# Late expert tiles split into three kinds instead of two, with the last segments' row scatters at every third tile

## The chip, the cores and the metric

One core of one Trainium2 chip runs the whole kernel. The time is device microseconds of one execution, and the number compared is the median of several runs. Engines go by their names in the profile: PE (matrix multiply; PEld is its weight load), DVE (vector), ACT (activation), POOL (GpSimd) and SP (the queue that issues most DMA transfers). L401 is line 401 of the kernel's file.

## The reference, cut to what matters

```
x = L0_attn_x                                  # (4, 1024, 128)
h = layernorm(x) * (1 + ca) + sa
x = x + ga * attn(h)                           # gated selective scan, state 16, width 256
h = layernorm(x) * (1 + cb) + sb
x = x + gb * moe(h)

def moe(h):                                    # 4096 tokens, 8 experts of 352, top 2
    probs = softmax(x @ router_w.T)
    top_w, top_idx = top_k(probs, 2)
    g, u = gate_w[e] @ x, up_w[e] @ x          # for the two chosen experts e
    y = sum_e w_te * down_w[e] @ (silu(g) * u)
```

## The kernel before

The 4096 tokens are eight segments of 512 (two for each of four batches). In a first stage the scan runs over the segments in order, 16 states each, and the steps of routing are spread into numbered gaps of that loop: 32 gaps make one window, and a segment's routing happens two windows after its scan. When the scan ends, segments 6 and 7 (the fourth batch) are not routed yet, and their gaps go on "beside" the tiles of the second stage: tile t takes gaps 2t and 2t+1 counted from gap 7 of window 8, for t up to 22.

The second stage is the mixture of experts over 71 tiles of 128 rows. Every routed row (token, expert) has been scattered by an indirect DMA of POOL into its expert's region of the table `token_rows` in memory; a tile is 128 consecutive rows of one region. Two small tables, `tile_row` and `expert`, say where each tile begins and which expert it takes. `full_table` fills the first 41 entries (FULL_TILES) while the scan still runs, with tiles that rows of segments 0 to 5 fill alone. `rest_table` fills the other 30 in gaps 9 to 19 of window 9, which lie beside tiles 17 to 22, when all eight segments are counted. It knows two kinds of tile for each expert (KINDS = 16): those that early rows reach without filling them, and those with late rows alone. Its wide intermediate lies in PSUM (bank FT).

For each tile k the engines do the following in their own order:

- SP: `load(k)` (L401) fetches the tile's rows as soon as tile k-4 has been transposed. Four buffers rotate.
- PE, `tile(k)`: transpose the rows of tile k+1, then `gate_up(k)` (12 matmuls), then `down(k-1)` (6 matmuls).
- ACT: copy the weights of tile k+1 (L1049), silu of tile k (L1059).
- DVE, `tile(k)`: copy the transposed rows of tile k+1 (`turned`, L1464), scale the output of tile k-2 (L1482), multiply silu by the up product of tile k (L1487). Ahead of that it does the gaps that lie beside tile k.
- POOL, iteration t: perhaps one of the 16 row scatters of a late segment (L460), then the scatter of tile t's output rows into `results` (L567).

Segment 6's scatters come in POOL's iterations 1, 3, ..., 15 and segment 7's in 19, 21, ..., 33. SP waits ahead of load 41 until the rest table and the scatters of both late segments have landed (L418 to L420). After load 63 (MIX_LOADS) SP waits until the outputs of the first 55 tiles (OLD_TILES) are written (L414), and then alternates one load of a tile with one 512 KB load of an early segment's results (`load_results`, L408), six in all. The last two segments' results are loaded when all 71 tiles have been written, and PE adds each segment's two results by transposing them into PSUM (`combine`).

Of the kernel before, what the change touches and what calls it, by code (L numbers as in the profile page):

```python
# [7 lines left out]
ALU = mybir.AluOpType  # L8
ACT = mybir.ActivationFunctionType
AX = mybir.AxisListType  # L10
ds = bass.ds

P = 128
BATCH, SEQ, HID = 4, 1024, 128
# [4 lines left out]
BANK = 512  # L19
# [15 lines left out]
REGION = NTOK  # L35
SPARE_TILES = EXPERTS - 1
FULL_TILES = EARLY * SEQ * TOPK // P - SPARE_TILES
OLD_TILES = EARLY * SEQ * TOPK // P + SPARE_TILES
TILES = NTOK * TOPK // P + SPARE_TILES
REST_TILES = TILES - FULL_TILES  # L40
SHARED_TILES, LAST_TILES = FULL_TILES, REST_TILES
KINDS = 2 * EXPERTS
MIX_LOADS = 63
ROW = HID + 8
TAIL_GAP, TAIL_TILES = 7, 23

# [21 lines left out]
def adaln_kernel(nc, xT_d, w1_d, w2_d, wo_d, xproj_d, dtw_d, alog_d, conv_d, cols_d, bo_d, router_d,  # L68
# [5 lines left out]
    with ctx:  # L74
# [3 lines left out]
        def sem(name):  # L78
            return ctx.enter_context(nc.semaphore(name))
# [94 lines left out]
        expert = sb("expert", [P, TILES], int32)  # L174
        tile_step = sb("tile_step", [P, REST_TILES])

        ring_all = ring[:, :, :, :].rearrange("p r a t -> p (r a t)")
        wmod = ring_all[:, 0:6 * P].rearrange("p (k m) -> p k m", k=6)
        w1 = ring_all[:, 2 * BANK:2 * BANK + MLP]
# [88 lines left out]
                             "o_filled", "o_read"))  # L268
        given = [sem(f"given{k}") for k in range(XS_SLOTS)]
        places_read = sem("places_read")  # L270
        results_loaded = [sem(f"results_loaded{k}") for k in range(GATH_SLOTS // CS)]
        mt_filled, mt_read, stored = (sem(n) for n in ("mt_filled", "mt_read", "stored"))

# [1 line left out]
        FRONT = 10  # L275
        SETUP = 15
        TABLE_GAP = 9
        TABLE_STEPS = ((0, 1, 5, 7, 11, 12, 13, 14, 15, 16, 17, 18), (0, 1, 3, 6, 10, 11, 12, 14, 16, 17, 18, 19))
        GROUP_STEPS = tuple(steps[-1] for steps in TABLE_STEPS)
        MOD_STEPS = 26  # L280
        CONSTS = 9
        PLACE_STEPS = 4
        ROUTE_STEPS = 16
        block = ctx.enter_context(nc.Block())

# [3 lines left out]
        def writes(b):  # L289

            return 16 * b * TOPK * CS
# [26 lines left out]
        def _(sp):  # L318
# [84 lines left out]
            def load_results(h):  # L403

                at = h % (GATH_SLOTS // CS)
                wait(sp, mt_filled, h - GATH_SLOTS // CS + 1)
                first = h * TOPK * BANK
                sp.dma_start(gath[:, at * CS:(at + 1) * CS, :, :].rearrange("p c j h -> p (c j h)"),  # L408
                             results[first:first + TOPK * BANK, :].rearrange("(p r) h -> p (r h)", p=P)
                             ).then_inc(results_loaded[at], 16)  # L410

            def results_given(tiles):
                for k in range(XS_SLOTS):
                    sp.wait_ge(given[k], 16 * len(range(k, tiles, XS_SLOTS)))  # L414

            for t in range(TILES):
                if t == FULL_TILES:
                    sp.wait_ge(group[1], GROUP_STEPS[1])  # L418
                    for g in range(SEG):
                        sp.wait_ge(written[g], writes(BATCH))  # L420
                load(t)
                if t == MIX_LOADS:
                    results_given(OLD_TILES)
                    sp.wait_ge(summed, STEPS * HALVES)
                if 0 <= t - MIX_LOADS < EARLY_SEGS:
                    load_results(t - MIX_LOADS)
            results_given(TILES)
            for h in range(EARLY_SEGS, SEGS):
                load_results(h)
# [2 lines left out]
        def _(pool):  # L432
# [121 lines left out]
                gap_work(2 * n + 1, s)  # L554

            for t in range(TILES):
                for f, first, step in ((EARLY_SEGS, 1, 2), (EARLY_SEGS + 1, 19, 2)):
                    i, rest = divmod(t - first, step)
                    if rest == 0 and 0 <= i < TOPK * CS:
                        if i == 0:  # L560
                            scatter_ready(f)
                        scatter(f, i // TOPK, i % TOPK)
                if t == 5:
                    tail_refine(SEGS - 1)
                pool.wait_ge(places_read, 2 * (t + 1))
                pool.wait_ge(o_read, t + 1)
                nc.gpsimd.indirect_dma_start(results,  # L567
                                             bass.IndirectOffsetOnAxis(ap=result_at[:, t % (2 * XS_SLOTS):t % (2 * XS_SLOTS) + 1],
                                                                       axis=0),
                                             ob[:, t % XS_SLOTS, :], None).then_inc(given[t % XS_SLOTS], 16)  # L570
# [499 lines left out]
        def _(dve):  # L1070
# [161 lines left out]
            def full_table(gap, wide, narrow):  # L1232
# [7 lines left out]
                count, whole, ends = (narrow[:, k * EXPERTS:(k + 1) * EXPERTS] for k in range(3))  # L1240
                left = fills[:, 0, :]
                per_tile = narrow[:, 3 * EXPERTS:3 * EXPERTS + tiles]
                done, touched = first_k[:, 0:EXPERTS], first_k[:, EXPERTS:]
                if gap == 9:
                    dve.wait_ge(read["prefix"], EARLY_SEGS)
                    then(V.tensor_tensor(count, starts[:, :], region_f[:, 0:EXPERTS], ALU.subtract))
# [9 lines left out]
                if gap == 12:  # L1256
                    then(V.tensor_tensor(ends, firsts[:, :], whole, ALU.add))
                    then(V.tensor_scalar(left, firsts[:, :], -1.0, float(FULL_TILES), ALU.mult, ALU.add), True)
                    then(V.scalar_tensor_tensor(done, left, 0.0, whole, ALU.max, ALU.min), True)
                    then(V.scalar_tensor_tensor(number[:, 0:EXPERTS], done, -1.0, touched, ALU.mult, ALU.add))  # L1260
                if gap == 13:
                    then(V.scalar_tensor_tensor(totals[:, 0:EXPERTS], whole, float(-P), region_1[:, :], ALU.mult, ALU.add))
                if gap == 14:
# [11 lines left out]
                if gap == 19:  # L1275
                    then(V.tensor_tensor(tile_row[:, 0:tiles], tile_128[:, 0:tiles], per_tile, ALU.add))

            def rest_table(gap, wide):

                then = counted(1, gap)  # L1280
                most, tiles = NTOK // P, REST_TILES
# [3 lines left out]
                pt = wide[:, 0:tiles * KINDS].rearrange("p (k e) -> p k e", e=KINDS)  # L1285
                per_tile = wide[:, tiles * KINDS:tiles * KINDS + tiles]
                count, ceil = fills[:, 0, :], fills[:, 1, :]
                touched = first_k[:, EXPERTS:]
                late_ = slice(FULL_TILES, TILES)
                if gap == 9:  # L1290
                    dve.wait_ge(read["prefix"], SEGS)
                    dve.wait_ge(group[0], GROUP_STEPS[0])
                    then(V.tensor_tensor(count, starts[:, :], region_f[:, 0:EXPERTS], ALU.subtract))
# [2 lines left out]
                                         tile_128[:, 0:most].unsqueeze(1).to_broadcast(per_expert), ALU.is_gt), True)  # L1296
                    then(V.reduce_sum(ceil, over, AX.X))
                if gap == 11:
                    then(V.tensor_tensor(number[:, EXPERTS:], ceil, touched, ALU.subtract), True)
                    then(V.tensor_tensor(pairs, before[:, :, :],  # L1300
                                         number[:, :].unsqueeze(1).to_broadcast([P, KINDS, KINDS]), ALU.mult), True)
                    then(V.reduce_sum(nth[:, :], pairs, AX.X))
# [12 lines left out]
                    then(V.reduce_sum(per_tile, pt, AX.X), True)  # L1315
                    then(V.tensor_scalar(tile_step[:, :], per_tile, float(KINDS - 1), None, ALU.min))
                if gap == 16:
                    then(V.tensor_scalar(per_tile, tile_step[:, :], float(EXPERTS), float(-EXPERTS), ALU.is_ge, ALU.mult), True)
                    then(V.tensor_tensor(expert[:, late_], tile_step[:, :], per_tile, ALU.add))
                if gap == 17:  # L1320
                    then(V.tensor_tensor(pt, pt, totals[:, :].unsqueeze(1).to_broadcast(per_tile_), ALU.mult))
                if gap == 18:
# [4 lines left out]
            def gap_work(gap, window):  # L1327
                front_, inner_, tail_ = places(gap, window)
                call = routed(window)
                if 0 <= window - 2 < SEGS:  # L1330
                    routing(gap, window - 2)
                if call is not None and gap == 8:
                    positions(call, FA if window < SEGS else FT)
                if window == SEGS - 1 and TABLE_GAP <= gap < TABLE_GAP + 11:
                    full_table(gap, FA, FB)
                if window == SEGS + 1 and TABLE_GAP <= gap < TABLE_GAP + 11:
                    rest_table(gap, FT)
                if tail_ is not None:
                    tail(gap, tail_)
                if inner_ is not None:  # L1340
                    project(gap, inner_)
                if front_ is not None:
                    front(gap, front_)
# [25 lines left out]
            V.tensor_copy(aside[:, :], aside_i[:, :]).then_inc(mod_step, 1)  # L1369
            dve.wait_ge(mod_filled, 1)  # L1370
            V.tensor_copy(mod[:, :, :], bank(4)[:, 0:6 * BATCH].rearrange("p (k b) -> p k b", k=6)).then_inc(mod_step, 1)
            dve.wait_ge(mod_step, 14)

            gates = mod[:, 2:6:3, :]
            V.tensor_scalar(modt[:, :, :], gates, -1.0, 0.25, ALU.mult, ALU.max).then_inc(mod_step, 1)
            dve.wait_ge(mod_step, 15)
            V.tensor_tensor(modt[:, :, :], modt[:, :, :], gates, ALU.max).then_inc(mod_step, 1)
            V.tensor_scalar(mod[:, 1:5:3, :], mod[:, 1:5:3, :], 1.0, None, ALU.add).then_inc(mod_step, 1)
            dve.wait_ge(mod_step, 17)
            V.tensor_scalar(gates, gates, 0.0, 2.0, ALU.is_ge, ALU.mult).then_inc(mod_step, 1)  # L1380
            dve.wait_ge(mod_step, 18)
            V.scalar_tensor_tensor(gates, gates, -1.0, modt[:, :, :], ALU.add, ALU.mult).then_inc(mod_step, 1)
            dve.wait_ge(mod_step, 19)
            V.tensor_scalar(gabo[:, :], mod[:, 2, :], bo[:, 0:1], None, ALU.mult).then_inc(mod_step, 1)
            V.tensor_scalar(gaquarter[:, :], mod[:, 2, :], 0.25, None, ALU.mult).then_inc(mod_step, 1)

# [148 lines left out]
```

## Time and profile before

| | us |
|---|---|
| three runs | 730.37, 725.88, 730.21 |
| median | 730.21 |
| profiled execution | 726.8 |
| its span, from the first to the last instruction | 725.1 |
| PE busy | 619.8 (85%) |
| DVE, ACT, POOL busy | 554.7, 546.8, 542.9 |

The span is that of the profiled execution; its own time is 1.7 us longer. Times below count from the span's start. The scan stage lasts until about 533 us, the tiles until about 707 us, and the rest is the combination of results.

### The profile page before, as it was taken

What the parts mean: (1) busy time and instruction counts of PE and PEld (TensorE: products, weight loads), DVE (VectorE), ACT (ScalarE), POOL (GpSimd) and SP (SyncE); (2) the same over time, 40 slices, a digit from 0 to 9 for tenths busy, and PEclk for the clock granted to TensorE, in tenths of its full rate; (3) what the DMA queues carried; (4) which work ended last, traced back from release to release, by engine and by line L of the source; (5) the groups of instructions that cost most, each with busy time, mean ns of one, the idle gap of its engine ahead of it and who ended that gap; (6) DMA issues with size and microseconds to landing.
All of it is one profiled execution on the core that took longest, in us unless ns stands there. A gap on an engine that the chain in (4) does not pass through costs nothing.

```text
span 725.1 us, 14493 instructions
## 1 busy us (share of the span) xinstructions
PE 619.8 (85%) x4435; PEld 515.6 (71%) x4435; DVE 554.7 (77%) x1170; ACT 546.8 (75%) x1024; POOL 542.9 (75%) x519
## 2 busy tenths in 40 slices
PE   3888889989979987987898897678869899999995
PEld 3445766867747766775676776567658889999994
DVE  4357688899897988988898898889974477555553
ACT  3269989979996997998799799597925755666650
POOL 3147989989899899999989999997953556744441
PEclk9999999999999999999999999899989999999997
DMA  7030445455633553433553344367601122222545
GB/s 228 2 117 2 118 118 139 108 142 162 215 100 101 155 143 103 114 98 101 137 148 101 101 116 123 108 169 174 167 24 47 57 63 81 85 65 64 155 137 186
DMA packets 65196, 82.93 MB, mean 114 GB/s; under 512 B 6960, under 2 KB 55152, under 8 KB 61024
## 3 DMA queue, kind: packets, MB, share of 16 engines
q1 hardware_dynamic: 59648, 70.78, 35.6%
q0 software_dynamic: 4320, 9.12, 3.7%
q10 hardware_dynamic: 1152, 2.10, 0.8%
q8 instruction: 38, 0.62, 0.4%
q14 instruction: 38, 0.31, 0.1%
HBM read 52.19 MB, written 29.78 MB: 113 GB/s over the span
## 4 chain that ended last, share of the span: by engine, by line
PE 41%; ACT 35%; issue 10%; DVE 8%; POOL 4%; DMA 2%; ACTq 0%; SPq 0%; DVEq 0%; POOLq 0%
PE psum L575 26%; PE psum L579 15%; ACT S L992 13%; ACT dA L1000 11%; POOL ring L550 2%; DVE ring L1353 2%; POOL S L530 1%; ACT L1000 1%; ACT L931 1%; ACT xn L896 1%; ACT soft L924 1%; ACT soft L931 1%; ACT soft L923 1%; ACT hT L878 1%; ACT u L901 1%
## 5 line engine op out<-in xcount | busy, mean ns | idle before, releaser
L550 POOL TENSOR_TENSOR ring<-ring,Cb 128x1024 f32<-128x1024 f32 x128 | 302.9, 2368 | 15.0 <-DVE ring L1353 9.6
L579 PEld LDWEIGHTS psum<-ident,S 128*128 128x128 f32 x1024 | 119.6, 143 | 133.0 <-issue 88.6
L579 PE MATMUL psum<-ident,S 128*128 128x128 f32 x1024 | 160.5, 280 | 61.1 <-issue 30.1
L992 ACT ACTIVATE S<-duT,BT 128x256 f32<-128x256 f32 x384 | 166.5, 501 | 29.0 <-DVE duT L1096 24.1
L1000 ACT ACTIVATE dA<-delta,A 128x512 f32<-128x512 f32 x256 | 178.5, 716 | 9.6 <-DVE ring L1353 9.5
L579 PE MATMUL psum<-ident,ring 128*128 128x128 f32 x1088 | 160.3, 279 | 5.0 <-DMA ring<-results 4.3
L1353 DVE TENSOR_TENSOR_SCAN ring<-dA,psum 128x512 f32<-128x512 f32 x128 | 150.5, 1207 | 11.4 <-PE psum L579 8.0
L1353 DVE TENSOR_TENSOR_SCAN ring<-dA,state,psum 128x512 f32<-128x512 f32 x128 | 157.9, 1266 | 1.4 <-PE psum L579 1.0
L579 PEld LDWEIGHTS psum<-ident,ring 128*128 128x128 f32 x1088 | 129.9, 144 | 6.1 <-DMA ring<-results 4.9
L567 POOL DMA_INDIRECT results<-xn,result_at x71 | 69.2, 974 | 82.1 <-DVE xn L1482 59.1
L575 PE MATMUL psum<-uT,S 128*128 128x128 f32 x852 | 109.1, 279 | 3.2 <-DVE uT L1464 2.7
L575 PEld LDWEIGHTS psum<-uT,S 128*128 128x128 f32 x852 | 103.0, 195 | 4.1 <-issue 4.1
L1049 ACT COPY S<-gateup_w 128x736 f32 x71 | 57.0, 805 | 50.5 <-PE psum L575 49.2
L530 POOL TENSOR_TENSOR S<-duT,BT 128x256 f32<-128x256 f32 x112 | 75.7, 677 | 5.6 <-DVE duT L1096 4.6
L460 POOL DMA_INDIRECT token_rows<-h2r,pos x64 | 65.0, 1016 | 17.6 <-issue 9.0
L1487 DVE TENSOR_TENSOR S<-S,psum 128x384 f32<-128x384 f32 x71 | 39.3, 553 | 49.0 <-ACT S L1059 45.6
L575 PE MATMUL psum<-hT,w1c 128*128 128x512 f32 x128 | 66.1, 616 | 2.1 <-ACT hT L878 2.1
L575 PE MATMUL psum<-soft,S 128*128 (+1 forms) x426 | 59.5, 276 | 2.0 <-DVE S L1487 1.9
L575 PEld LDWEIGHTS psum<-soft,S 128*128 128x128 f32 (+1 forms) x426 | 53.2, 192 | 2.8 <-issue 2.8
L1059 ACT ACTIVATE S<-psum 128x384 f32<-128x384 f32 x71 | 34.9, 491 | 23.5 <-PE psum L575 22.7
L496 POOL TENSOR_SCALAR xT<-xT,gabo 128x1024 f32<-128x1024 f32 x4 | 11.5, 2871 | 33.6 <-PE psum L579 25.1
L1464 DVE COPY uT<-psum 128x128 f32<-128x128 f32 x71 | 20.6, 290 | 13.4 <-PE psum L579 13.1
(226 smaller groups left out, 751.8 us busy)
## 6 DMA issues: line engine op xcount, KB each, us to landing
Cb<-c_rows SPq DMA_DIRECT2D x32, 1024.0 KB, 6.0
token_rows<-zeros SPq DMA_DIRECT2D x64, 272.0 KB, 7.1
uT<-token_rows SPq DMA_DIRECT2D x71, 68.0 KB
ring<-results SPq DMA_DIRECT2D x8, 512.0 KB, 5.0
xT<-in_xT SPq DMA_DIRECT2D x4, 512.0 KB, 5.5
out_T<-xT ACTq DMA_DIRECT2D x8, 256.0 KB, 2.3
stage<-in_xT SPq DMA_DIRECT2D x6, 256.0 KB, 7.8
gateup_w<-in_gate SPq DMA_DIRECT2D x1, 1408.0 KB, 9.8
```

What stands on the lines that cost most here:

```text
L460: nc.gpsimd.indirect_dma_start(token_rows, bass.IndirectOffsetOnAxis(ap=pos[:, j, g * CS + c:g * CS + c + 1], axis=0), h2r[:, j, g * CS + ...
L530: nc.gpsimd.tensor_tensor(S[:, k % S_SLOTS, CS - own:, :], duT[:, s % 2, CS - own:, :], BT[:, s % 2, CS - own:, n:n + 1].to_broadcast([P, ...
L550: nc.gpsimd.tensor_tensor(ring[:, k % RING], ring[:, k % RING], Cb[:, group_ % 2, own, :].unsqueeze(1).to_broadcast([P, HALVES, BANK]), AL ...
L567: nc.gpsimd.indirect_dma_start(results, bass.IndirectOffsetOnAxis(ap=result_at[:, t % (2 * XS_SLOTS):t % (2 * XS_SLOTS) + 1], axis=0), ob[ ...
L575: return nc.tensor.matmul(out, lhsT, rhs, start=start, stop=stop)
L579: return nc.tensor.matmul(out, block_in, ident[at, at], is_transpose=True, start=start, stop=True, skip_group_check=True)
L992: nc.scalar.activation(S[:, k % S_SLOTS, c, :], duT[:, s % 2, c, :], ACT.Identity, scale=BT[:, s % 2, c, n:n + 1]).then_inc(scaled_act, 1)
L1000: nc.scalar.activation(dA[:, (k * HALVES + a) % DA_SLOTS, :], delta[:, s % 2, a, :], ACT.Exp, scale=A[:, a, n:n + 1]).then_inc(da_ready, 1)
L1049: nc.scalar.copy(both_w[:, par % 2, :], gateup_w[:, ds(e * 2 * INTER, INTER + NIN * P)]).then_inc(weights_copied, 1)
L1059: nc.scalar.activation(silu[:, par % 2, :], PG(par)[:, 0:NIN * P], ACT.Silu).then_inc(silu_ready, 1)
L1353: V.tensor_tensor_scan(ring[:, k % RING, a, :], dA[:, (k * HALVES + a) % DA_SLOTS, :], db(k, a), state[:, n, a:a + 1] if s % SEG else 0.0, ...
L1487: V.tensor_tensor(innerT[:, par % 2, :], silu[:, par % 2, :], PU(par)[:, 0:NIN * P], ALU.mult).then_inc(inner_ready, 1)
```

## The change

The late tiles get three kinds for each expert (KINDS = 24): tiles that rows of segments 0 to 6 fill, tiles that early rows reach but segments 0 to 6 don't fill, and the rest. The first kind comes first, so that tiles 41 to 48 (up to the new MID_TILES = 49) hold no row of segment 7. SP waits for segment 6's scatters ahead of load 41, and for segment 7's ahead of load 49. OLD_TILES becomes 63 and MIX_LOADS 68, and the three `load_results` for which no tile load is left follow directly. The scatters of segment 6 move to POOL's iterations 1, 4, ..., 22 and those of segment 7 to 24, 27, ..., 45. A new function `whole_tiles`, six dependent DVE instructions in gap 9 of window 8 (beside tile 1), counts the tiles that segment 6 fills. `rest_table` works with 24 kinds, has one instruction more in gap 16, and keeps its wide intermediate in SBUF (`dA_all`, free since the scan's end) instead of PSUM. One instruction leaves `full_table`, one joins the setup.

```
-OLD_TILES = EARLY * SEQ * TOPK // P + SPARE_TILES
+MID_TILES = (EARLY * SEQ + BANK) * TOPK // P - SPARE_TILES
+OLD_TILES = (EARLY * SEQ + BANK) * TOPK // P + SPARE_TILES
-KINDS = 2 * EXPERTS
-MIX_LOADS = 63
+KINDS = 3 * EXPERTS
+MIX_LOADS = 68
...
             for t in range(TILES):
                 if t == FULL_TILES:
                     sp.wait_ge(group[1], GROUP_STEPS[1])
-                    for g in range(SEG):
-                        sp.wait_ge(written[g], writes(BATCH))
+                    sp.wait_ge(written[0], writes(BATCH))
+                if t == MID_TILES:
+                    sp.wait_ge(written[1], writes(BATCH))
                 load(t)
...
+            for h in range(TILES - MIX_LOADS, EARLY_SEGS):
+                load_results(h)
             results_given(TILES)
...
             for t in range(TILES):
-                for f, first, step in ((EARLY_SEGS, 1, 2), (EARLY_SEGS + 1, 19, 2)):
+                for f, first, step in ((EARLY_SEGS, 1, 3), (EARLY_SEGS + 1, 24, 3)):
...
+            def whole_tiles(wide):
+                s = [0]
+                def then(ins):
+                    ins.then_inc(whole_step, 1)
+                    s[0] += 1
+                    dve.wait_ge(whole_step, s[0])
+                most = (EARLY_SEGS + 1) * BANK // P
+                per_expert = [P, EXPERTS, most]
+                over = wide[:, 0:EXPERTS * most].rearrange("p (e k) -> p e k", e=EXPERTS)
+                done, whole, reached = (first_k[:, k * EXPERTS:(k + 1) * EXPERTS] for k in range(3))
+                dve.wait_ge(read["prefix"], EARLY_SEGS + 1)
+                dve.wait_ge(group[0], GROUP_STEPS[0])
+                then(V.tensor_tensor(fills[:, 0, :], starts[:, :], region_f[:, 0:EXPERTS], ALU.subtract))
+                then(V.tensor_tensor(over, fills[:, 0, :].unsqueeze(2).to_broadcast(per_expert),
+                                     tile_127[:, 0:most].unsqueeze(1).to_broadcast(per_expert), ALU.is_gt))
+                then(V.reduce_sum(whole, over, AX.X))
+                then(V.tensor_tensor(number[:, 0:EXPERTS], whole, done, ALU.subtract))
+                then(V.tensor_tensor(reached, reached, whole, ALU.max))
+                then(V.tensor_tensor(number[:, EXPERTS:2 * EXPERTS], reached, whole, ALU.subtract))
...
+                if window == SEGS and gap == TABLE_GAP:
+                    whole_tiles(dA_all)
                 if window == SEGS + 1 and TABLE_GAP <= gap < TABLE_GAP + 11:
-                    rest_table(gap, FT)
+                    rest_table(gap, dA_all)
```

## Rows read from the trace of the kernel before

**Rows 1.** The page: busy time of each engine, and PE's busy tenths in 40 slices.
```profile
PE 619.8 (85%) x4435; PEld 515.6 (71%) x4435; DVE 554.7 (77%) x1170; ACT 546.8 (75%) x1024; POOL 542.9 (75%) x519
...
PE   3888889989979987987898897678869899999995
```

**Rows 2.** Stretches: length, busy PE, PEld, DVE, ACT, POOL, then granted clock.
```profile
543.81:546.58 2.77, 2.77 (x13) 2.77 (x14) 0.42 (x3) 0.12 (x1) 0.00 (x0) 0.50 0.11 28
597.00:657.00 60.00, 60.00 (x540) 60.00 (x539) 37.83 (x154) 36.22 (x57) 36.42 (x38) 1.00 0.26 76
```

**Rows 3.** Chain of waits, end of the span: start, length, what.
```profile
709.25 2.80 DMA results<-xn,result_at
...
712.17 5.73 DMA ring<-results
```

**Rows 4.** Timeline beside tiles 0 and 1: start, length, instruction, idle before.
```profile
542.61 0.55 DVE L1487 TENSOR_TENSOR S<-S,psum 128x384 f32<-128x384 f32 x1
543.07 0.68 DVE L1126 SCALAR_TENSOR_TENSOR yg<-gate,psum 128x512 f32<-128x512 f32 x1
...
543.81 1.12 PE L579 MATMUL psum<-ident,ysb 128*128 128x128 f32 x4 [1.57 <-DVE yg L1126]
```

**Rows 5.** Timeline of DVE beside tiles 18 to 21, steps of the rest table.
```profile
594.06 0.16 DVE L1299 TENSOR_TENSOR number<-fills,first_k 128x8 f32<-128x8 f32 x1
594.26 0.43 DVE L1300 TENSOR_TENSOR psum<-before,number 128x256 f32<-128x256 f32 x1
594.72 0.42 DVE L1302 TENSOR_REDUCE nth<-psum 128x16 f32<-128x256 f32 x1
...
597.15 0.67 DVE L1312 TENSOR_TENSOR psum<-tile_f,last_k 128x480 f32<-128x480 f32 x1
...
602.34 0.28 DVE L1464 COPY uT<-psum 128x128 f32<-128x128 f32 x1
```

**Rows 6.** Timeline of PE: the transposes of tiles 23 and 49.
```profile
602.78 0.29 PE L579 MATMUL psum<-ident,uT 128*128 128x128 f32 x1
...
658.00 0.27 PE L579 MATMUL psum<-ident,uT 128*128 128x128 f32 x1
```

**Rows 7.** Timeline of POOL: beside the table; segment 7's last scatter; output 44.
```profile
597.32 1.31 POOL L567 DMA_INDIRECT results<-xn,result_at  x1 [1.34 <-DVE xn L1482]
...
631.32 0.96 POOL L460 DMA_INDIRECT token_rows<-h2r,pos  x1 [0.30 <-issue]
...
655.50 0.97 POOL L567 DMA_INDIRECT results<-xn,result_at  x1 [1.16 <-DVE xn L1482]
```

**Rows 8.** SP's wait ahead of load 41, its issue, then queue packets, MB, share (635.4 to 636.0).
```profile
SPq L420 <- DMA token_rows<-h2r,pos: 1.9, 1, 1.9
...
634.49 0.34 SPq L401 DMA_DIRECT2D uT<-token_rows  x1
...
q1 hardware_dynamic: 144, 0.07, 45.0%
```

**Rows 9.** Timeline near the end: load 68, output 62, transposes of tiles 69 and 70.
```profile
690.76 0.34 SPq L401 DMA_DIRECT2D uT<-token_rows  x1
...
693.68 0.97 POOL L567 DMA_INDIRECT results<-xn,result_at  x1 [1.15 <-DVE xn L1482]
...
700.42 0.28 PE L579 MATMUL psum<-ident,uT 128*128 128x128 f32 x1
...
702.54 0.28 PE L579 MATMUL psum<-ident,uT 128*128 128x128 f32 x1
```

**Rows 10.** All transfers of line L408: from issue to landing.
```profile
DMA to landing us min/median/max: 3.6/5.0/7.3
```

**Rows 11.** Timeline around tile 8's normalisation.
```profile
566.00 0.55 DVE L1487 TENSOR_TENSOR S<-S,psum 128x384 f32<-128x384 f32 x1
...
566.25 0.20 POOL L488 TENSOR_TENSOR trs<-trs 128x4 f32<-128x4 f32 x1
566.49 1.37 DVE L1076 TENSOR_SCALAR xn<-psum,tstat,trs 128x128 f32<-128x128 f32 x4
```

## The prediction before the run

> **What bounds the kernel now.** I read the page first. PE is busy for 619.8 of 725.1 us; of its digits in 40 slices, those from slice 33 on (580 us and later) are nines, but for the last [rows 1]. The stretches say it exactly: from 597 to 657 us, which holds all of segment 7's scatters, PE is busy for 60.00 of 60.00 us at clock 1.00, DVE for 37.83 and POOL for 36.42 [rows 2]. A tile takes 2.12 us (transposes of two neighbours at 700.42 and 702.54 [rows 9]). So PE sets the pace, and POOL, which the change unloads, does not. The reader is to see that there is no idle time on PE in the stretch whose scatters are moved: whatever the change eases there can't show. The chain of waits ends with the last tile's outputs (2.80 us to land), the load of segment 6's results (5.73 us) and PE's last transposes; the change leaves these alone [rows 3]. So the change is worth what it does to PE at five places.
>
> **1. Gap 9 of window 8: six new instructions.** Beside tile 1 DVE multiplies the gate into the first half of y (L1126) at 543.07, right behind L1487 with no idle time; PE waits 1.57 us for exactly that [rows 4]. `whole_tiles` is put ahead of L1126 in DVE's order, and each of its six instructions waits for the one before. Four are 8 wide: 0.16 us, and 0.20 from start to start [rows 5]. Two run over 8 x 28 = 224 elements. 256 elements take 0.43 and 0.46 from start to start, 480 take 0.67, so an element costs (0.67 - 0.43)/224 = 1.07 ns [rows 5] and 224 elements about 0.43 from start to start. Sum 4 x 0.20 + 2 x 0.43 = 1.66 us. PE has nothing else to do there, so all of it lies on the path: **+1.7 us** (1.5 to 1.8).
>
> **2. The rest table with 24 kinds.** The two instructions on pairs grow from 256 to 576 elements, +0.34 us each; the four over 30 tiles from 480 to 720, +0.26 each; gap 16 has one more, +0.22. Sum 0.68 + 1.04 + 0.22 = 1.94 us, spread over tiles 18 to 21. Is it covered? DVE works there without a break: the copy for tile 22 ends at 602.62, and PE's transpose of tile 23, which waits for it, starts at 602.78 [rows 5, 6], about the 0.16 us that a semaphore takes. PE has no slack left at that point, so I count all: **+1.9 us** (1.4 to 2.1; the low end if PE's order still hides a half microsecond).
> The scratch moves from PSUM to SBUF, and more instructions read two SBUF operands while POOL issues scatters. One row shows such an overlap: POOL's scatter at 597.32 took 1.31 us against 0.97 beside the 480-element comparison [rows 5, 7]. POOL then idles over a microsecond ahead of each scatter (1.34 [rows 7]), so +0.34 there costs nothing. The Trainium skill (SBUF — State Buffer, Who interferes with whom) says that a vector instruction with two SBUF inputs contends with a GpSimd instruction that reads SBUF, and that the loser blocks until the other ends. By that rule DVE could be the one that waits; that is the fourth rival, and the row shows POOL stretched and not DVE.
>
> **3. The new wait ahead of load 49.** This is the largest term. Segment 7's last scatter is now in POOL's iteration 45, behind the scatter of output 44, which starts at 655.50 because DVE releases it then, whatever POOL's load [rows 7]. It takes 0.97, and the next scatter starts 0.30 behind: 656.77. To land it needs what its counterpart needed. That one started at 631.32, and SP waited for it for 1.9 us from the end of load 40's issue (631.71), so until 633.6: 2.3 us [rows 7, 8]. So 659.07. SP issued load 41 at 634.49, 0.89 behind the release [rows 8]: load 49 at 659.96. Its 144 packets pass between 635.4 and 636.0, up to 1.5 us from the issue [rows 8]: 661.5. PE wants to transpose tile 49 at 658.00 [rows 6], and since that stands ahead of tile 48's matmuls in its order, everything behind it waits: **+3.5 us** (3.2 to 4.2). In the kernel before, the same wait held load 41, issued at 634.49 for a transpose due at 658.00 - 8 x 2.12 = 641.0, and PE lost nothing. Loads 50 to 52 queue behind load 49 on SP, but have 2.12 us more for each.
>
> **4. PE's clock after that stall.** After the waits around 541 to 544 us the granted clock was 0.50 of full speed (1.2 GHz) for the whole stretch 543.81 to 546.58 [rows 2]: 2.77 us of work, half of it lost. Nearest to a stall of 3.5 us with PE idle ahead of dense matmuls is this row: **+1.4 us** (0 if the clock holds, up to 1.7). In place 1 the clock is low already, and I count nothing there.
>
> **5. The end of the tiles.** SP issues load 68 at 690.76 and now waits for output 62, whose scatter starts at 693.68 [rows 9]; with 2.80 us to land [rows 3], until 696.5. Queued behind that wait are loads 69 and 70 and all six loads of results. Load 69 follows one load of results, 0.3 + 0.9 us later at about 697.7, load 70 at about 699.2 behind a second. PE wants these tiles at 700.42 and 702.54 [rows 9]. Alone a tile's load takes 1.5 us, and there would be no loss; if it has to wait for the 512 KB ahead of it, 3.6 to 5.0 us from issue to landing [rows 10], tile 70 comes at 699 + 4.7 = 703.7 at worst and the loss is 1 to 2 us. I take **+0.5 us** (0 to 3). The later loads of results have until PE's combination comes to them, behind the last tile.
> The Trainium skill (DMA: Bandwidth & Descriptors, Queues, rings and completion order) has each DMA engine consume one queue's descriptors in ring order. By that sentence alone the upper value would hold; no row here shows a tile's load that was needed right behind a load of results.
>
> **Without cost.** One DVE instruction less in the scan stage (0.2 us, beside ACT's longer work), one more in the setup, and segment 6's scatters up to iteration 22: load 41 still comes long after. POOL's iteration 5 no longer holds a scatter ahead of the refinement of the last segment's statistics, whose last step ended at 566.45, 0.04 ahead of the normalisation on DVE; but DVE had L1487 until 566.55 as well [rows 11], so nothing is won.
>
> **Sum.** 1.7 + 1.9 + 3.5 + 1.4 + 0.5 = 9.0 us on the profiled execution: 726.8 + 9.0 = 735.8. That execution lies 3.4 us under the median of the runs shown (730.21), and by the median it would be 739.2. The four executions shown scatter over 4.5 us, so I take a value between, **738 us**.
>
> **Rivals.**
> - *The stall at tile 49 is hidden.* If PE is late anyway, or the last scatter lands about 3.5 us earlier than I count, only places 1 and 2 stay: +3.6 to +4, about 732 to 734. For it: in the kernel before the same wait cost nothing. Against: POOL can't scatter ahead of output 44. 0.14.
> - *The end is worse.* Loads 69 and 70 each wait for loads of results ahead of them, and the outputs of the last tiles land late among those 3 MB: 3 to 5 us at place 5 instead of 0.5, +12 to +14, about 741 to 743. 0.14.
> - *Faster.* The one place where a moved scatter stands in the chain is iteration 5. If L1487 there comes earlier than I think, because it is not ACT that sets it, the refinement without the 1.27 us of a scatter ahead of it brings normalisation, and everything behind, forward by up to 1.3 us: 726.8 - 1.3 = 725.5. It decides only if L1487 ends before about 565.2 and if places 1 to 3 find cover. Against: L1487 ends at 566.55 [rows 11]. 0.04.
> - *DVE blocked by POOL.* If each of the five long two-input instructions (224, 256, 576, 720, 720 elements) waits for one scatter of 0.97, +4.9 on top: about 743. By the rule cited in place 2; the row of 1.31 us speaks for the other loser. 0.05.
>
> **How the numbers follow.** The forecast has 0.63. The terms' low ends sum to 6.1, from the lowest run 732; the high ends to 12.8, from the median 743. With the first rival and most of the second the range is 731 to 744. A measurement of this kernel tells about 1% (7 us) from no change. The forecast of +9.0 us is 1.2%, so about three quarters of its 0.63 lie beyond that bound; with the second and fourth rivals, slower by over 1% has 0.64. The first rival and the rest give 0.33 within 1%, the third most of 0.03 for faster.
>
> **What would show it.** In the changed profile: the wait of PE for `yg` beside tile 1 near 3.2 us; DVE without a break beside tiles 18 to 22, and PE waiting there for the copy L1464; one wait of PE for the DMA of `token_rows` of 3 to 4 us at tile 49, then a stretch at clock 0.50; SP's wait for the scatters near 9 us. A PE without idle time around tile 49 makes the prediction wrong in its main term, and a PE that waits for `token_rows` once more at tile 69 or 70 makes it too low.

## The result, and the profile after

The changed kernel takes 737.83 us (median; 736.26 to 740.22), beside 730.27 for the kernel before in the same comparison: ratio 1.0112, interval 1.0092 to 1.0133. The ratio is worked out from the single runs and isn't the quotient of the two medians: by the medians the change costs 7.6 us, by the ratio 8.2 (6.7 to 9.7). The forecast was 738 us. The profiled execution took 737.51 us with a span of 735.8.

The page, with the rows that answer to [rows 1]:

```profile
span 735.8 us, 14502 instructions
...
PE 621.9 (85%) x4435; PEld 517.3 (70%) x4435; DVE 558.1 (76%) x1177; ACT 547.0 (74%) x1024; POOL 544.3 (74%) x519
...
PE   3888789989878988987897996868778899998995
```

PE has 2.1 us more of busy time and the span 10.7 us more: what came in is mostly idle PE, and the 8 in the middle of the nines at the end is one place of it.

Where it came in, by PE's instructions. Each column is the time between two starts in the timeline (the first of gate_up(0), the transposes of the tiles named) and the last one to the end of the span; us.

| profiled execution of | gate_up(0) to 2 | 2 to 17 | 17 to 24 | 24 to 48 | 48 to 49 | 49 to 70 | 70 to end |
|---|---|---|---|---|---|---|---|
| kernel before | 11.21 | 44.78 | 15.47 | 50.91 | 2.12 | 44.54 | 22.54 |
| changed kernel | 14.07 | 45.52 | 17.34 | 50.90 | 5.70 | 44.61 | 23.34 |
| difference | +2.86 | +0.74 | +1.87 | -0.01 | +3.58 | +0.07 | +0.80 |
| prediction's place | 1 | none | 2 | none | 3 | 4, 5 | 5 |

These sum to 9.9; another 0.8 lies ahead of the tiles. By medians the change costs 7.6, so the pair of profiles overstates it by 3.1. Of that surplus some 1.9 is in the first two columns, beyond the 1.7 of the new instructions, in stretches at half clock (below).

**Place 1.** DVE beside tile 1, and PE behind it (start, length, instruction, idle before and its releaser):

```profile
545.08 0.16 DVE L1300 TENSOR_TENSOR fills<-starts,region_f 128x8 f32<-128x8 f32 x1
545.27 0.39 DVE L1301 TENSOR_TENSOR dA<-fills,tile 128x224 f32<-128x224 f32 x1
545.70 0.39 DVE L1303 TENSOR_REDUCE first_k<-dA 128x8 f32<-128x224 f32 x1
...
546.73 0.69 DVE L1133 SCALAR_TENSOR_TENSOR yg<-gate,psum 128x512 f32<-128x512 f32 x1
547.47 1.11 PE L586 MATMUL psum<-ident,ysb 128*128 128x128 f32 x4 [3.22 <-DVE yg L1133]
```

From the first of the six instructions to `yg` 1.65 us pass, all of it idle time of PE: its wait is 3.22 where it was 1.57 [rows 4]. Two stretches of the changed kernel show what else grew there (length; busy time of PE, PEld, DVE, ACT, POOL; granted clock of PE):

```profile
534.30:540.30 6.00, 6.00 (x31) 6.00 (x32) 1.98 (x1) 1.29 (x2) 1.95 (x1) 0.56 0.05 14
...
546.73:553.30 6.57, 5.80 (x24) 5.38 (x25) 2.25 (x6) 1.29 (x2) 0.00 (x0) 0.50 0.04 11
```

In the first 6 us of the tiles, ahead of anything that the change adds, the mean clock is 0.56 (0.76 in the kernel before), and behind the wait it is at half speed (1.2 GHz) for 6.57 us where it was for 2.77 [rows 2].

**Place 2.** DVE's long steps of the table, and PE's transposes beside them:

```profile
598.43 0.76 DVE L1333 TENSOR_TENSOR dA<-before,number 128x576 f32<-128x576 f32 x1
...
602.01 0.91 DVE L1345 TENSOR_TENSOR dA<-tile_f,last_k 128x720 f32<-128x720 f32 x1
...
604.81 0.39 DVE L1349 TENSOR_SCALAR tile_step<-dA 128x30 f32<-128x30 f32 x1
...
601.17 0.30 PE L586 MATMUL psum<-ident,uT 128*128 128x128 f32 x1 [0.72 <-DVE uT L1500]
...
606.22 0.30 PE L586 MATMUL psum<-ident,uT 128*128 128x128 f32 x1 [0.55 <-DVE uT L1500]
...
609.02 0.30 PE L586 MATMUL psum<-ident,uT 128*128 128x128 f32 x1 [0.43 <-DVE uT L1500]
```

576 elements take 0.76 and 720 take 0.91, which is 1.04 ns an element, beside 1.07 from [rows 5]. PE, which lost 0.6 us there in the kernel before (15.47 for seven tiles of 2.12), now waits tile after tile for DVE's copy.

**Place 3.** POOL's last scatters, SP's load and PE at tile 49:

```profile
661.75 0.96 POOL L574 DMA_INDIRECT results<-xn,result_at  x1 [1.16 <-DVE xn L1518]
663.02 0.97 POOL L467 DMA_INDIRECT token_rows<-h2r,pos  x1 [0.30 <-issue]
...
666.08 2.61 SPq L405 DMA_DIRECT2D uT<-token_rows  x3
...
667.83 0.33 PE L586 MATMUL psum<-ident,uT 128*128 128x128 f32 x1 [3.42 <-DMA uT<-token_rows]
```

and SP's wait for the scatter (engine, line, what for: total, times, longest), then PE's stretch behind the stall:

```profile
SPq L402 <- DMA token_rows<-h2r,pos: 10.4, 1, 10.4
```
```profile
667.83:671.00 3.17, 3.17 (x28) 3.17 (x29) 1.90 (x9) 1.29 (x2) 0.97 (x1) 1.00 0.25 66
```

The last scatter starts 0.31 behind the output's, the load is issued 3.06 later, and PE has it 1.75 after that. PE's idle time of 3.42 us is the largest single wait that the change added. Behind it the clock is 1.00: it did not fall here.

**Place 5.** The wait of PE for the last load of results, which is 4.3 us in the kernel before (it follows the chain's 5.73 [rows 3]):

```profile
PE psum L586 <- DMA ring<-results: 4.9, 1, 4.9
```

### The profile page after: what moved, and what is told of

The parts are those of the page before. It is cut to its first block, busy times and chain, and to the rows that moved or that the text cites. A ratio compares the mean times of both kernels' runs of the same rounds, so it can differ in the third digit from the quotient of the medians.

```text
span 735.8 us, 14502 instructions
## 1 busy us (share of the span) xinstructions
PE 621.9 (85%) x4435; PEld 517.3 (70%) x4435; DVE 558.1 (76%) x1177; ACT 547.0 (74%) x1024; POOL 544.3 (74%) x519
## 4 chain that ended last, share of the span: by engine, by line
PE 44%; ACT 36%; issue 8%; DVE 8%; DMA 2%; POOL 1%; SPq 0%; ACTq 0%; DVEq 0%; POOLq 0%
PE psum L582 27%; PE psum L586 16%; ACT S L999 14%; ACT dA L1007 11%; DVE ring L1389 2%; ACT xn L903 1%; DMA ring<-results 1%; ACT soft L931 1%; ACT soft L930 1%; ACT L1007 1%; ACT u L908 1%; ACT hT L885 1%; PE psum L747 1%; ACT L938 1%; DVE duT L1103 1%
## 5 line engine op out<-in xcount | busy, mean ns | idle before, releaser
L582 PE MATMUL psum<-hT,w1c 128*128 128x512 f32 x128 | 67.7, 630 | 2.1 <-ACT hT L885 2.1
```

The source lines that it names most:

```text
L582: return nc.tensor.matmul(out, lhsT, rhs, start=start, stop=stop)
```

## The experiments

Each of the first five takes one of the changed kernel's places away or makes it worse; the next two work on the kernel before.

**Scatters at every second tile again** (places 3 and 4; the rest of the change stays):

```
-                for f, first, step in ((EARLY_SEGS, 1, 3), (EARLY_SEGS + 1, 24, 3)):
+                for f, first, step in ((EARLY_SEGS, 1, 2), (EARLY_SEGS + 1, 19, 2)):
```

> The changed kernel with the row scatters of both late segments at every second tile again (iterations 1 to 15 and 19 to 33), so that segment 7's last one lands long before load 49. If the late scatter is what PE waits for at tile 49: that wait (3.42 us in the changed kernel's profile) is gone, about 3.6 us less than the changed kernel, some 734 us, 1.006 of the kernel before; the waits beside tile 1 (3.2 us for yg) and for the copies beside tiles 18 to 21 stay. If scatters at every second tile crowd POOL and the wait only moves to another place (the rival): less than 1 us gained, about 737.

Measured: 732.81 us, ratio 1.0038 (1.0019 to 1.0057). Tile 48 to 49 takes 2.12 again, 49 to 70 takes 44.54. That is 5.0 us less than the changed kernel, give or take 2.0 by the two intervals. It is more than the 3.58 of the stall; the other 1.4, which the profiled execution of the changed kernel doesn't show, lies within that uncertainty.

**One iteration later** (place 3 made worse by 2.12 us):

```
-                for f, first, step in ((EARLY_SEGS, 1, 3), (EARLY_SEGS + 1, 24, 3)):
+                for f, first, step in ((EARLY_SEGS, 1, 3), (EARLY_SEGS + 1, 25, 3)):
```

> The changed kernel with segment 7's scatters one iteration later (25, 28, ..., 46). If PE's wait at tile 49 is set by the output scatter that stands ahead of the last row scatter in POOL's order, one iteration costs one tile: the wait grows from 3.4 by 2.12 to 5.5 us and the time by 2 to 3 us (PE's clock is then low behind it more often), about 740.2 us, 1.013 to 1.016. If the wait comes from the transfers themselves (crowded DMA queues, a slow load of the tile; the rival): it does not follow the iteration by a tile's length, and the time changes by less than 1 us.

Measured: 740.95 us, 1.0161 (1.0143 to 1.0178), at the upper end of what was expected. PE's wait grew with the scatter, and this time the clock fell behind it:

```profile
PE psum L586 <- DMA uT<-token_rows: 5.7, 1, 5.7
```
```profile
669.40:672.80 3.40, 2.76 (x13) 2.76 (x14) 0.68 (x4) 0.49 (x1) 0.81 (x1) 0.50 0.25 57
```

So the iteration of the last scatter sets the stall: one tile of 2.12 later, the wait is 2.3 us longer, and tile 48 to 49 takes 2.2 more (7.94).

**The six instructions elsewhere** (place 1): they go to tiles 10 to 12, two a tile, between the output scaling and the silu product of DVE.

```
+            WHOLE_AT = {10: (0, 2), 11: (2, 4), 12: (4, 6)}
...
             def tile(k, par, rnd):
...
+                between(k)
                 if k < TILES:
                     dve.wait_ge(silu_ready, k + 1)
...
-                if window == SEGS and gap == TABLE_GAP:
-                    whole_tiles(dA_all)
```

> The changed kernel with the six new counting instructions taken out of gap 9 (ahead of yg, beside tile 1) and put two each into tiles 10, 11 and 12, where DVE waits for silu. If they cost because they stand ahead of yg: PE's wait for yg falls from 3.2 to 1.6 us and the low clock behind it is shorter, together 1.7 to 2.4 us less, about 735.5 us, 1.007 to 1.009. If DVE's work as such is the cost, wherever it stands (the rival): the wait comes back at tiles 10 to 12 and the time stays at 737 to 738.

Measured: 736.38 us, 1.0086 (1.0053 to 1.0118). PE's wait for `yg` is 1.57 again:

```profile
547.17 0.66 PE L586 MATMUL psum<-ident,ysb 128*128 128x128 f32 x4 [1.57 <-DVE yg L1133]
...
665.56:671.00 5.44, 5.44 (x26) 5.44 (x27) 1.91 (x9) 1.29 (x2) 0.96 (x1) 0.50 0.24 63
```

The second row is PE from the end of the stall at tile 49 on, which is 3.5 us in this kernel too: here the clock was at 0.50 for 5.44 us, and 49 to 70 took 47.18 in place of 44.61.

**The rest table spread** (place 2): its 20 steps go to tiles 17 to 28, one to four a tile, in the same place of DVE's order.

```
+            REST_AT = (0, 2, 4, 5, 6, 10, 11, 12, 13, 17, 18, 19, 20)
...
+                between(k)
...
-                if window == SEGS + 1 and TABLE_GAP <= gap < TABLE_GAP + 11:
-                    rest_table(gap, dA_all)
```

> The changed kernel with the twenty steps of the rest table spread over tiles 17 to 28, in DVE's place between the scaling of an output and the product with silu, in place of two gaps per tile beside tiles 17 to 22. If the 24 kinds cost because DVE fell behind PE in four tiles: PE's waits for the copy of transposed rows (2.3 us) are gone, 1.8 to 2.3 us less, about 735.7 us, 1.007 to 1.008. If what costs is the contention of SBUF operands with POOL's scatters (the rival): the steps take as long in the new places, PE still waits, and less than 0.7 us is gained.

Measured: 736.16 us, 1.0077 (1.0049 to 1.0105). Tile 17 to 24 takes 14.88, which is seven tiles of 2.12: PE waits for the table no more. Two stretches of it, the first 6 us of the tiles and PE behind the stall at tile 49:

```profile
534.67:540.67 6.00, 6.00 (x42) 6.00 (x42) 2.33 (x2) 1.30 (x2) 1.96 (x1) 0.75 0.05 14
...
667.40:670.80 3.40, 3.40 (x18) 3.40 (x18) 1.23 (x5) 1.03 (x3) 0.96 (x1) 0.51 0.31 81
```

**All three at once:**

> The three edits of the other kernels of this job together: scatters at every second tile, counting at tiles 10 to 12, the table at tiles 17 to 28. What stays of the change is the order of the late tiles, 24 kinds, and the later loads of results. If the three waits of PE are the whole loss: 3.6 + 2.0 + 2.0 = 7.6 us less than the changed kernel, 729.5 to 730.5 us, 0.999 to 1.001 of the kernel before. If the later wait for results and the six loads at the end carry a part (the rival): 1 to 3 us stay, 1.002 to 1.004.

Measured: 728.84 us, 0.9979 (0.9959 to 0.9998), 9.0 us less than the changed kernel by the medians and 9.7 by the ratios. Singly the three gave 5.0, 1.45 and 1.67, sum 8.1, and by the ratios 9.9. They add, as near as these intervals can tell (each gain is known to 2 or 3 us), and no other cost of that size is left in the change.

**The kernel before with its table spread:**

> The kernel before (16 kinds, none of the change) with its rest table spread over tiles 17 to 28 as in the run with the table spread. In the kernel before, PE lost about 0.5 us to the table beside tiles 18 and 19. By the account of occupancy: 0.5 to 0.6 us less than the kernel before, 0.999, and the stretch from tile 17's to tile 24's transpose 14.9 instead of 15.47 us. If spreading had other merits that made the run with all three edits faster than the kernel before (the rival): 1 us or more, 0.998 or less.

Measured: 729.73 us, 0.9998 (0.9983 to 1.0013). Tile 17 to 24 took 14.88 instead of 15.47, as in the other, but 0.6 us can't be told from no change in the time.

**A better kernel?** The late gaps are paired in another way: gaps 8 and 9 beside tile 0, 10 and 11 beside tile 1, instead of 7 and 8, 9 and 10. ScalarE's two steps for the last segment's statistics then stand in one pair. The first version has the spread table as well, and GpSimd's refinement of these statistics in iteration 4 instead of 5, ahead of one scatter.

```
+FIRST_BESIDE = 8
...
-            for gap in range(TAIL_GAP):
+            for gap in range(FIRST_BESIDE):
...
-                gap = TAIL_GAP + i
+                gap = FIRST_BESIDE + i
...
-                if t == 5:
+                if t == 4:
                     tail_refine(SEGS - 1)
```

> The same kernel as the one before it in this job, and the late gaps begin with gap 8 at tile 0 instead of gap 7, so that the gaps with the logarithm (18) and the exponential (19) of the last segment lie beside the same tile and ACT loads one table less, and the first half of yg comes ahead of tile 0's product on DVE; the refinement moves to POOL's iteration 4. If the waits of PE beside tiles 0 to 8 (1.57 us for yg, 0.7, 0.5, 0.9 and 1.4 us around ACT's table loads) are paid on the path like the changed kernel's: 1.3 to 3.5 us less than the kernel before, 0.995 to 0.998. If ACT has the time anyway (the rival): 0.999 as without it.

Measured: 723.42 us, 0.9912 (0.9894 to 0.993): 6.3 us gained where 1.3 to 3.5 were expected. So its parts were run by themselves, the pairing first; beside it ran the changed kernel with all three repairs, the pairing and the moved refinement:

> The kernel before with one edit: the late gaps start with gap 8 beside tile 0, so that gaps 8 and 9, 10 and 11 and so on share their tiles in other pairs; the rest table stays in three tiles, and the refinement on GpSimd stays in iteration 5. If the pairing carries the whole gain of the kernel that also spread the table and moved the refinement (ratio 0.9912), 0.990 to 0.993 (about 724 us), with three table loads of ScalarE in a row where the kernel before has four, and the wait of PE for yg under 1 us instead of 1.57. If the moved refinement carries a part, 0.994 to 0.997 (726 to 728 us), and the normalisation of tile 8 comes no earlier behind the gate-and-up of tile 0 than in the kernel before. If the profile's segments are all there is, one table load of 1.28 us and 1.0 us of the yg wait, 0.997.

> The changed kernel with all three of its prices taken away (scatters at every second tile, the six new instructions and the rest table in the place on VectorE beside tiles 10 to 12 and 17 to 28), and besides the other pairing of the late gaps and the refinement in iteration 4. If the gains add, the 728.84 us of the kernel without the pairing lose what the pairing gave the kernel before (6.3 us), and it takes 722 to 723 us, ratio 0.989 to 0.991, the same as the kernel before with that pairing: then the split into three parts is worth nothing by itself. If the split frees GpSimd time that the pairing can use, it is under 0.988 (721 us). If the six instructions or the table stand in the way of the pairing, over 0.993 (725 us).

Measured: pairing alone 728.69 us, 0.9992 (0.9967 to 1.0016), by its median none of the three cases expected; the repaired changed kernel 724.51 us, 0.994 (0.9919 to 0.9961), less of a gain than expected if the gains added (0.989 to 0.991). Why pairing alone gives nothing stands in its timeline at the normalisation of tile 8:

```profile
564.56 0.97 POOL L461 DMA_INDIRECT token_rows<-h2r,pos  x1 [0.30 <-issue]
...
566.75 0.20 POOL L489 TENSOR_TENSOR trs<-trs 128x4 f32<-128x4 f32 x1
...
566.98 1.36 DVE L1077 TENSOR_SCALAR xn<-psum,tstat,trs 128x128 f32<-128x128 f32 x4 [3.95 <-POOL trs L489]
...
568.40 0.66 PE L580 MATMUL psum<-ident,xn 128*128 128x128 f32 x4 [3.27 <-DVE xn L1077]
```

DVE is ready 3.95 us earlier and waits for the refinement, which on POOL stands behind the output scatter of iteration 4 and the row scatter of iteration 5 (the first row). The last two runs move the refinement by itself, and with the pairing (the table as it was):

> The kernel before with the refinement of the last segment's statistics in GpSimd's iteration 4 instead of 5, ahead of one scatter, and nothing else. In the profile before, the refinement ends 0.04 us ahead of the normalisation of tile 8 and VectorE is busy with L1487 until then as well, so VectorE sets that point and the move gives nothing: 0.998 to 1.002, 729 to 731 us. If the refinement is what sets it (the third rival of the prediction), up to 1.3 us earlier: 0.998 or below, and the gain of the kernel with spread table, other pairs and moved refinement (0.9912) is the refinement's own.

> The kernel before with the other pairing of the late gaps and the refinement in iteration 4, and the rest table left in three tiles. Pairing alone gave 0.9992, with a wait of 3.95 us of VectorE for the refinement ahead of the normalisation of tile 8. If the two belong together (pairing brings the normalisation forward, the refinement has to come forward with it), 0.991 to 0.994 (723.5 to 725.5 us), that wait gone, and the 0.6 us of the spread table missing from the kernel that had it as well. If the table was needed too, 0.997 or more.

Measured: the refinement alone 729.22 us, 0.999 (0.9969 to 1.0012); with the pairing 724.10 us, 0.9919 (0.989 to 0.9948). With both, the same point in the timeline:

```profile
561.71 0.20 POOL L489 TENSOR_TENSOR trs<-trs 128x4 f32<-128x4 f32 x1
...
563.11 1.36 DVE L1077 TENSOR_SCALAR xn<-psum,tstat,trs 128x128 f32<-128x128 f32 x4
...
565.13 0.60 PE L580 MATMUL psum<-ident,xn 128*128 128x128 f32 x4
```

The normalisation comes 3.87 us earlier than with pairing alone, neither DVE nor PE waits for it, and the kernel is 6 us faster than the kernel before and 13.7 faster than the changed one. What the pairing itself gives stands on ScalarE, ahead of that point: its changes of tables, in the kernel before and then in this one,

```profile
556.53 1.28 ACT L941 ACT_TABLE_LOAD   x1
...
559.08 1.28 ACT L1059 ACT_TABLE_LOAD   x1
...
560.88 1.28 ACT L944 ACT_TABLE_LOAD   x1
...
563.10 1.28 ACT L1059 ACT_TABLE_LOAD   x1
```
```profile
555.91 1.28 ACT L942 ACT_TABLE_LOAD   x1
...
557.52 1.28 ACT L945 ACT_TABLE_LOAD   x1
...
559.73 1.28 ACT L1060 ACT_TABLE_LOAD   x1
```

are three instead of four, since the two steps no longer have a silu (L1059) between them, and the last is 3.37 us earlier. That these loads are what brings DVE's L1487 forward is read from the order of the rows; no run changes them by themselves. Neither half alone can be told from no change (0.9992 and 0.999, each known to 0.0025). No gain of the split shows on top: repaired, with the pairing and the moved refinement, it stands at 0.994, its interval overlapping with that of 0.9919. Whether its own instructions cost a microsecond or two there stays open.

## Why the prediction was right, point by point

**What bounds the kernel** held. From tile 24 to 48, where the moved scatters ease POOL, PE took 50.90 us before and after.

**Place 1** was sized rightly: 1.65 us measured by the timeline, 1.7 predicted. The column of the table shows +2.86, but four profiles separate the clock from it. From the start of gate_up(0) to `yg`, in us:

| clock of the first 6 us | without the six instructions | with them | difference |
|---|---|---|---|
| 0.76, 0.75 | 9.56 (kernel before) | 11.27 (changed, table spread) | 1.71 |
| 0.57, 0.56 | 10.69 (kernel before, table spread) | 12.43 (changed) | 1.74 |

The slower start costs 1.1 us with and without them, so it is the execution's and not the change's. The timed gain of taking the six away (1.45 us by medians, 1.9 by the ratios) agrees with 1.7, but is known only to 2.8 us. That nothing is to be counted for the clock in this place was a choice, and the profiles speak against it. The first two columns together take 59.6 to 59.8 us in all four profiles with the six instructions beside tile 1 (the changed kernel, scatters at every second tile, one iteration later, table spread). In five without them there, and with the gaps paired as before, they take 56.0 to 56.2 four times and 58.8 once. That is 3.1 us on average, 1.4 more than was counted. The times can't decide it, so whether a term of about a microsecond is missing here stays open.

**Place 2** was right in size (+1.87, predicted +1.9) and in cause: spreading the same steps took it back, to 14.88.

**Place 3** was right: +3.58 measured, +3.5 predicted, and each link is there: the scatter 0.31 behind the output's, 3.06 to the load's issue (2.3 and 0.89 were counted), 1.75 to the transpose (1.5 counted). Two runs show that the scatter's iteration is the cause: scatters at every second tile took the stall away, an iteration later made it longer by as much. SP waited 10.4 us, near the 9 forecast.

**Place 4**, +1.4, was right on average and wrong as a certainty. The stall of 3.4 to 3.5 us at tile 49 left the clock at 1.00 in the changed kernel's profile, and at 0.50 in the next two profiles with the same stall (the six instructions elsewhere, the table spread), where tiles 49 to 70 took 2.6 and 2.1 us longer (0.2 of the latter is one more wait for a load). The mean of the three is 1.6. The prediction said "then a stretch at clock 0.50", and its own range of 0 to 1.7 was too narrow at the top by a microsecond. The timed 5.0 us of stall and clock together, less 3.58, gives 1.4 as well, but is known only to 2.0.

**Place 5**, +0.5, did not show at the tiles of the changed kernel: 49 to 70 grew by 0.07 us, so loads 69 and 70 came in time. In three later profiles that keep this end, PE did wait for such a load: 0.24 us at tile 69 (table spread), 0.17 at tile 70 (all three at once) and 0.41 at tile 69 (repaired, with the pairing). From the last of these, SP's issue of load 69 and PE's transpose of tile 69:

```profile
693.85 0.34 SPq L406 DMA_DIRECT2D uT<-token_rows  x1
...
697.66 0.33 PE L587 MATMUL psum<-ident,uT 128*128 128x128 f32 x1 [0.41 <-DMA uT<-token_rows]
```

Behind a load of results the tile's load reached PE 3.6 to 4.1 us after its issue in these three, where load 49 took 1.75. So the slower of the prediction's two cases is the one that held there, and the price stayed small because SP issued these loads nearly early enough. The wait for the last load of results grew from 4.3 to 4.9 us, but the last column lies between 22.2 and 23.3 in kernels with scatters at every second tile as well (22.20 in the first experiment, 23.30 with all three), so that 0.6 isn't the change's for certain. The term was too large by most of its 0.5.

**The number.** The terms sum to +9.0, which is 735.8 from the profiled execution and 739.2 from the median; 738 was a value chosen between the two. That it came within 0.2 us of the median is luck. What the working itself can claim is that +9.0 lies inside the measured 6.7 to 9.7, with a term too large at place 5 and perhaps one missing at place 1.

**The rivals.** The stall was not hidden, and the end was not worse. Faster by POOL's iteration 5: the refinement moved forward by itself gave 0.999. In its profile it ends at 565.28, and the normalisation still starts at 567.97, without idle time behind DVE's L1487, which waited 2.87 us for ScalarE shortly before: L1487 sets that point, as the prediction had it. It was worth something only when the pairing brought L1487 forward: this is the very condition that the prediction gave for this rival (it decides if L1487 comes earlier), and the changed kernel doesn't meet it. DVE blocked by POOL: the long instructions took 0.76 and 0.91, what their elements cost. In the changed kernel they came first; in the first experiment L1333 came second and took 0.76 as well (below). The one instruction of DVE that was longer beside a scatter cost 0.2 us.

## What to carry to other kernels

A wait that covers a whole stage can be split so that its first part comes sooner, but what its second part waits for must not be put later by the same change: here the last scatter came 12 iterations later and the load that needs it only 8 tiles later. Compute from the trace when the last producer can land and compare it with when the consumer is due; the difference was the largest term, to a tenth of a microsecond. Ask first what the wait costs: here PE lost nothing to it before, and with its three costs repaired the split stands at 0.9979, hardly a gain. And where two engines' work meets at one instruction, moving either alone may give nothing, as it did here; read after each step which of them had its result last.

## What the runs showed of the hardware

**An indirect DMA's issue on POOL was held up by a DVE instruction with two SBUF operands, and didn't hold one up.** Four of POOL's scatters beside the table took longer than 0.97 us. Three of them, and one that didn't:

```profile
598.62 1.40 POOL L574 DMA_INDIRECT results<-xn,result_at  x1 [0.97 <-DVE xn L1518]
...
602.17 1.58 POOL L574 DMA_INDIRECT results<-xn,result_at  x1 [0.89 <-DVE xn L1518]
604.26 0.96 POOL L574 DMA_INDIRECT results<-xn,result_at  x1 [0.51 <-issue]
607.21 1.36 POOL L574 DMA_INDIRECT results<-xn,result_at  x1 [1.99 <-DVE xn L1518]
```

The three start inside L1333, L1345 (both above) and L1355, which read two SBUF operands and still had 0.57, 0.75 and 0.53 us to run. They took 0.43, 0.61 and 0.39 too long: each time the rest of DVE's instruction less 0.14. The price fell on POOL, which idles ahead of each scatter, and so on nobody. The Trainium skill (SBUF — State Buffer, Who interferes with whom) calls the ports that the two engines share an exclusive lock, which the one who issues first has for the whole instruction while the other blocks. These rows agree for the case that DVE comes first. The other order doesn't agree: in the first experiment L1333 started 0.48 us into a scatter and took 0.76, as long as it takes without one:

```profile
597.69 0.95 POOL L467 DMA_INDIRECT token_rows<-h2r,pos  x1 [0.30 <-DVE xn L1518]
...
598.17 0.76 DVE L1333 TENSOR_TENSOR dA<-before,number 128x576 f32<-128x576 f32 x1
```

One instruction of DVE was longer beside a scatter. L1349 (30 wide, one SBUF operand) started in the middle of the scatter at 604.26, took 0.39 us where its neighbour of the same size, L1351, took 0.18, and ended at 605.20, when the scatter ended at 605.22. Three of the experiments show it at 0.38 to 0.39 too. Why this one waits and L1333 doesn't, no run shows.

**The same stall, and two clocks behind it.** Behind 3.42 us of idle PE at tile 49 the clock was 1.00, behind 3.52 and 3.5 it was 0.50 and 0.51, in kernels whose work is the same there. A single profile can't price what a stall does to the clock. Nor could the profiled pair here, which differs by 10.7 us of span where the medians differ by 7.6.
